# ScalarE takes the token normalisation and one rounding step of a transformer block's token stage

## What was changed

- ScalarE computes `x + neg_mean` and then multiplies by `rstd` (`normalise_x`), two passes per tile, two tiles ahead; VectorE's `x_chain` starts at step 2. VectorE forms `neg_mean` with the variances.
- Step 8 of `h_chain`, `max(hr, 1.5) * 2^22`, becomes `relu(2^22 * hr - 1.5 * 2^22)` on ScalarE (`floor_h`); steps 9 and 10 add the missing `1.5 * 2^22` back in a three-operand instruction.
- VectorE's subtraction `rest_of_qk` moves from behind step 6 to the place of step 8.
- ScalarE's loop over the tiles is cut at other places, so that the waits for `rstd` come ahead of the tiles that need it.

```diff
+            def normalise_x(s, i):
+                if not isinstance(s, int) or s >= 2:
+                    act.wait_ge(xn_turned, s - 1)
+                    act.wait_ge(x_step, (s - 1) * X_DVE)
+                nc.scalar.activation(xn[i], x_all[:, ds(s * E, E)], ACT.Identity, bias=neg_mean[:, ds(s, 1)]).then_inc(x_centred, 1)
+                act.wait_ge(x_centred, s + 1)
+                nc.scalar.activation(xn[i], xn[i], ACT.Copy, scale=rstd[:, ds(s, 1)]).then_inc(xn_ready, 1)
...
+            def floor_h(s):
+                act.wait_ge(h_step, s * H_DVE + FLOORED - 1)
+                nc.scalar.activation(hr, hr, ACT.Relu, bias=floor_bias[:], scale=ROUNDER).then_inc(h_floored, 1)
...
-            def tile_step(s, i, stored, before=True, this=True, after=True):
+            def tile_step(s, i, stored, before=True, this=True, after=True, floor=True, ahead=True):
                 if before:
                     copy_hq(s - 2)
+                if floor:
+                    floor_h(s - 1)
                 if after:
                     copy_xn(s + 1)
                 if this:
                     middle_of_qk(s, i)
                     silu_of(s)
+                if ahead:
+                    normalise_x(s + 2, i)
                 if after:
                     copy_xq_v_qk(s + 1, 1 - i, stored)
...
             def x_chain(s, i, step):
-                if step == 1:
-                    if not isinstance(s, int) or s >= 2:
-                        dve.wait_ge(xn_turned, s - 1)
-                    ins = V.tensor_scalar(xn[i], x_all[:, ds(s * E, E)], mean_var[:, ds(2 * s, 1)], rstd[:, ds(s, 1)],
-                                          ALU.subtract, ALU.mult)
+                if step == X_FIRST:
+                    dve.wait_ge(xn_ready, s + 1)
...
+                elif step == FLOORED + 1:
+                    dve.wait_ge(h_floored, s + 1)
...
-                elif step == 8:
-                    ins = V.tensor_scalar(hr, hr, 1.5, ROUNDER, ALU.max, ALU.mult)
                 elif step == 9:
-                    ins = V.tensor_tensor(hw, hw, hr, ALU.add)
+                    ins = V.scalar_tensor_tensor(hw, hr, 1.5 * ROUNDER, hw, ALU.add, ALU.add)
                 elif step == 10:
-                    ins = V.tensor_tensor(hw, hr, hw, ALU.subtract)
+                    ins = V.scalar_tensor_tensor(hw, hr, 1.5 * ROUNDER, hw, ALU.add, ALU.subtract)
...
                 for step in range(1, CHAIN + 1):
-                    if this:
+                    if this and step != FLOORED:
                         h_chain(s, step)
-                    if after[1] and 2 <= step <= X_DVE:
+                    if after[1] and X_FIRST <= step <= X_LAST:
                         x_chain(s + 2, i, step)
-                    if after[0] and step == 6:
+                    if after[0] and step == FLOORED:
                         rest_of_qk(s + 1, 1 - i)
-                if after[2]:
-                    x_chain(s + 3, 1 - i, 1)
```

More of the change, by code:

```diff
@@ L52 @@
 W_CHAIN = CHAIN - 1
-X_DVE, X_POOL = 8, 3
+X_FIRST, X_LAST = 2, 8
+X_DVE, X_POOL = X_LAST - X_FIRST + 1, CHAIN - X_LAST
+FLOORED = 8
+H_DVE = CHAIN - 1
 HPU = 4
@@ L188, in block_kernel @@
         std = sb("std", [P, TILES])
+        neg_mean = sb("neg_mean", [P, TILES])
+        floor_bias = sb("floor_bias", [P, 1])
         x_small = [sb(f"x_small{i}", [P, 4, XB]) for i in range(2)]
@@ L269, in block_kernel @@
         x_step, x_late, h_step = sem("x_step"), sem("x_late"), sem("h_step")
+        bias_set, mean_ready, x_centred, xn_ready, h_floored = (sem(n) for n in ("bias_set", "mean_ready", "x_centred", "xn_ready", "h_floored"))
         xn_turned, xn_copied = sem("xn_turned"), sem("xn_copied")
@@ L449, in x_chain @@
             def x_chain(s, i, step):
-                if step == X_DVE + 1:
+                if step == X_LAST + 1:
                     pool.wait_ge(x_step, (s + 1) * X_DVE)
                 else:
-                    pool.wait_ge(x_late, s * X_POOL + step - 1 - X_DVE)
+                    pool.wait_ge(x_late, s * X_POOL + step - 1 - X_LAST)
                 if step == 9:
@@ L464, in x_chain @@
                 ins.then_inc(x_late, 1)
-            for step in range(X_DVE + 1, CHAIN + 1):
+            for step in range(X_LAST + 1, CHAIN + 1):
                 x_chain(0, 0, step)
@@ L609, in turn_xn @@
             def turn_xn(s, i):
-                pe.wait_ge(x_step, s * X_DVE + 1)
+                pe.wait_ge(xn_ready, s + 1)
                 if not isinstance(s, int) or s >= 1:
@@ L657, in up @@
                 if not isinstance(s, int) or s >= 1:
-                    pe.wait_ge(h_step, (s - 1) * CHAIN + 1)
+                    pe.wait_ge(h_step, (s - 1) * H_DVE + 1)
                 expand(up_ps, wu_t, up_done)
             def turn_hq(s):
-                pe.wait_ge(h_step, s * CHAIN + CHAIN)
+                pe.wait_ge(h_step, (s + 1) * H_DVE)
                 if not isinstance(s, int) or s >= 1:
@@ L811, in unit @@
                         done = after[h]
-            pe.wait_ge(h_step, (TILES - 1) * CHAIN + 1)
+            pe.wait_ge(h_step, (TILES - 1) * H_DVE + 1)
             pe.wait_ge(qk_rested, TILES)
@@ L883, in std_of @@
                 nc.scalar.activation(std[:, LN_PARTS[i]], rstd[:, LN_PARTS[i]], ACT.Sqrt).then_inc(std_done, 1)
-            std_of(0)
+            def normalise_x(s, i):
[5 more added lines that the diff above has]
+                nc.scalar.activation(xn[i], xn[i], ACT.Copy, scale=rstd[:, ds(s, 1)]).then_inc(xn_ready, 1)
+            std_of(0)
+            act.wait_ge(bias_set, 1)
+            act.wait_ge(mean_ready, 1)
+            act.wait_ge(rstd_ready, 1)
+            for i in range(2):
+                normalise_x(i, i)
             for m in range(3):
@@ L919, in silu_of @@
                 if not isinstance(s, int) or s >= 1:
-                    act.wait_ge(h_step, (s - 1) * CHAIN + 1)
+                    act.wait_ge(h_step, (s - 1) * H_DVE + 1)
                 act.wait_ge(gate_done, s + 1)
                 nc.scalar.activation(silu, gate_ps[:, 0:HIDDEN], ACT.Silu).then_inc(silu_done, 1)
+            def floor_h(s):
+                act.wait_ge(h_step, s * H_DVE + FLOORED - 1)
+                nc.scalar.activation(hr, hr, ACT.Relu, bias=floor_bias[:], scale=ROUNDER).then_inc(h_floored, 1)
             def copy_hq(s):
@@ L936, in tile_step @@
                     silu_of(s)
+                if ahead:
+                    normalise_x(s + 2, i)
                 if after:
                     copy_xq_v_qk(s + 1, 1 - i, stored)
-            tile_step(-1, 1, 0, before=False, this=False)
+            tile_step(-1, 1, 0, before=False, this=False, floor=False, ahead=False)
             std_of(1)
-            tile_step(0, 0, 0, before=False)
+            act.wait_ge(rstd_ready, 2)
+            tile_step(0, 0, 0, before=False, floor=False)
             tile_step(1, 1, 1, before=False)
@@ L952, in _ @@
             std_of(2)
-            with act.Fori(5, TILES // 2 - 1) as k:
+            tile_step(11, 1, 6)
+            act.wait_ge(rstd_ready, 3)
+            tile_step(12, 0, 6)
+            with act.Fori(6, TILES // 2 - 2) as k:
                 tile_step(2 * k + 1, 1, k + 1)
                 tile_step(2 * k + 2, 0, k + 1)
-            tile_step(TILES - 1, 1, 0, after=False)
-            tile_step(TILES, 0, 0, this=False, after=False)
-            tile_step(TILES + 1, 1, 0, this=False, after=False)
+            tile_step(TILES - 3, 1, TILES // 2 - 1)
+            tile_step(TILES - 2, 0, TILES // 2 - 1, ahead=False)
+            tile_step(TILES - 1, 1, 0, after=False, ahead=False)
+            tile_step(TILES, 0, 0, this=False, after=False, ahead=False)
+            tile_step(TILES + 1, 1, 0, this=False, after=False, floor=False, ahead=False)
             def exps(n, step):
@@ L1037, in _ @@
             V.memset(hq[:, HIDDEN:HC * P], 0.0).then_inc(pads_set, 1)
+            V.memset(floor_bias[:], -1.5 * ROUNDER).then_inc(bias_set, 1)
             V.memset(chunk_max[:], -3.0e38)
@@ L1052, in variances @@
                                 ALU.add).then_inc(var_ready, 1)
+                V.tensor_scalar(neg_mean[:, lo:hi], mean_var[:, 2 * lo:2 * hi].rearrange("p (t c) -> p t c", c=2)[:, :, 0], -1.0, None,
+                                ALU.mult).then_inc(mean_ready, 1)
             def layernorm(i):
@@ L1066, in x_chain @@
                 top, up, neg, inv = (x_small[i][:, r, :] for r in range(4))
-                if step == 1:
-                    if not isinstance(s, int) or s >= 2:
-                        dve.wait_ge(xn_turned, s - 1)
-                    ins = V.tensor_scalar(xn[i], x_all[:, ds(s * E, E)], mean_var[:, ds(2 * s, 1)], rstd[:, ds(s, 1)],
-                                          ALU.subtract, ALU.mult)
+                if step == X_FIRST:
+                    dve.wait_ge(xn_ready, s + 1)
                 else:
-                    dve.wait_ge(x_step, s * X_DVE + step - 1)
```

(18 more changed lines are left out.)

## The program it belongs to

```python
# x: (2, 2048, 256) float32; 4096 tokens, 16 heads of 16, hidden width 704
def fp4_quant_dequant(x):                 # blocks of 16 along the last axis
    scale = max(max(abs(block)) / 6, 1e-12)
    q = _GRID[searchsorted(_MID, abs(block / scale))] * sign(block) * scale
def fp4_linear(x, w):
    return fp4_quant_dequant(x) @ fp4_quant_dequant(w).T

xn = (x - mean(x)) / sqrt(var(x) + 1e-5)
q, k, v = xn @ (W + lora).T               # one each, LoRA of rank 8
attn = softmax(q k^T / 4 + alibi + causal mask) v @ Wp.T
h = silu(fp4_linear(xn, w_gate)) * fp4_linear(xn, w_up)
out = x + attn + fp4_linear(h, w_down)
```

## The kernel as it stood

| what | value |
|---|---|
| time, median of 3 runs | 1403.73 us (1400.96 to 1406.45) |
| span of the profiled execution | 1394.3 us |
| TensorE (PE) busy | 1317.6 us, 95% |
| VectorE (DVE) busy | 1150.4 us, 83% |
| ScalarE (ACT) busy | 785.8 us, 56% |
| GpSimd (POOL) busy | 227.2 us, 16% |
| mean granted TensorE clock | 0.974 of full speed |

### One profiled run, no edit

How to read it: one execution, slowest core, us unless ns; L and a number is a source line. 1 busy time by engine, 2 the same in 40 slices (tenths; PEclk the granted TensorE clock), 3 DMA queues, 4 the chain that set the end, 5 groups by cost and what they waited for, 6 DMA issues and landing times.

```text
span 1394.3 us, 28407 instructions
## 1 busy us (share of the span) xinstructions
PE 1317.6 (95%) x8036; PEld 656.5 (47%) x8036; DVE 1150.4 (83%) x2737; ACT 785.8 (56%) x1684; POOL 227.2 (16%) x314
## 2 busy tenths in 40 slices
PE   6799999799997999999999999999999999999998
PEld 4577777577773333333333333343333333334337
DVE  8989999699998899678978969887878987898603
ACT  1333354254431466666666766676667667666782
POOL 5534344244440000000000000000000000000002
PEclk9999999899997799999999999999999999999999
DMA  6011113711127000160070070043025007000003
GB/s 214 12 36 34 34 34 65 99 34 34 34 45 94 1 2 2 20 76 2 2 95 2 2 92 6 2 59 37 3 33 65 2 2 95 2 2 2 2 1 120
DMA packets 71595, 52.22 MB, mean 37 GB/s; under 512 B 53823, under 2 KB 64855, under 8 KB 71471
## 3 DMA queue, kind: packets, MB, share of 16 engines
q1 hardware_dynamic: 71470, 50.69, 21.6%
HBM read 33.51 MB, written 16.78 MB: 36 GB/s over the span
## 4 chain that ended last, share of the span: by engine, by line
PE 66%; issue 11%; DVE 9%; DMA 6%; POOL 4%; ACT 2%; SPq 0%; DVEq 0%; POOLq 0%; ACTq 0%
PE bank L785 18%; PE bank L737 17%; PE bank L766 15%; PE bank L646 5%; DMA arena<-neg_rows 4%; PE bank L675 3%; DVE chunk_max L1210 3%; PE bank L851 2%; PE bank L639 2%; DMA qk_scratch<-arena 2%; DVE bank L1216 2%; POOL arena L456 2%; PE bank L769 2%; POOL arena L481 1%; PE bank L632 1%
## 5 line engine op out<-in xcount | busy, mean ns | idle before, releaser
L968 ACT ACTIVATE arena<-bank 128x512 f32<-128x512 f32 (+3 forms) x1280 | 592.6, 543 | 302.4 <-PE bank L766 151.1
L1210 DVE TENSOR_REDUCE chunk_max<-bank 128x1 f32<-128x512 f32 x768 | 503.8, 686 | 62.1 <-PE bank L737 56.2
L737 PE MATMUL bank<-arena 99*128 99x512 bf16 (+3 forms) x1280 | 451.5, 361 | 12.3 <-DVE chunk_max L1216 7.8
L766 PE MATMUL bank<-arena 102*128 102x512 bf16 (+3 forms) x1280 | 412.0, 353 | 15.0 <-DMA arena<-neg_rows 9.4
L785 PE MATMUL bank<-arena 128*32 128x512 f32 (+3 forms) x2560 | 303.4, 546 | 1.3 <-ACT o_t L978 1.2
L737 PEld LDWEIGHTS bank<-arena 99*128 99x128 bf16 x1280 | 121.8, 98 | 357.5 <-DVE chunk_max L1210 179.4
L1216 DVE CUSTOM_DVE_ANT_0 bank<-bank,mask_row 128x128 f32<-128x128 f32 (+3 forms) x512 | 249.4, 498 | 28.7 <-PE bank L737 25.1
L766 PEld LDWEIGHTS bank<-arena 102*128 102x128 bf16 x1280 | 125.4, 99 | 106.7 <-ACT arena L968 37.6
L519 POOL CAST neg_parts<-neg_max 128x16 bf16<-128x16 f32 x32 | 8.1, 254 | 828.5 <-DVE neg_max L1226 828.5
L769 PE MATMUL bank<-mask_col,ident_b 128*128 128x128 bf16 x512 | 105.9, 222 | 0.2
L675 PE MATMUL bank<-wd_t,arena 128*128 128x256 f32 x384 | 92.1, 389 | 11.0 <-ACT arena L927 11.0
(11 more groups left out here) (120 smaller groups left out, 1276.8 us busy)
## 6 DMA issues: line engine op xcount, KB each, us to landing
arena<-qk_scratch SPq DMA_DIRECT2D x96, 256.0 KB
qk_scratch<-arena SPq DMA_DIRECT2D x96, 128.0 KB, 1.9
out_dram<-x_all SPq DMA_DIRECT2D x8, 512.0 KB, 2.9
x_all<-in_L_attn_x_dram SPq DMA_DIRECT2D x1, 2304.0 KB, 13.9
x_all<-in_L_attn_x_dram SPq DMA_DIRECT2D x1, 1536.0 KB, 10.3
arena<-neg_rows SPq DMA_DIRECT2D x96, 4.0 KB
arena<-alibi_dram SPq DMA_DIRECT2D x8, 96.0 KB
arena<-in_L_ffn_w_down_dram SPq DMA_DIRECT2D x1, 704.0 KB, 11.5
```

Source lines behind the costliest of these rows:

```text
L737: nc.tensor.matmul(ring_ps[slot][:, 0:keys], q_t[i][0:ROWS_MAX, h, t * P:(t + 1) * P], k_t[i][0:ROWS_MAX, h, c * GROUP:c * GROUP + keys], ...
L766: last = nc.tensor.matmul(score_ps[h][:, off:GROUP], k_t[i][0:ROWS_EXP, h, kb * P:(kb + 1) * P], q_t[i][0:ROWS_EXP, h, g * GROUP + off:(g ...
L968: nc.scalar.activation(probs[step % 2][:, h, off:GROUP], score_ps[h][:, off:GROUP], ACT.Exp).then_inc(exped, 1)
L1210: V.tensor_reduce(dst, ring_ps[slot][:, 0:keys], AX.X, ALU.max).then_inc(ring_taken, 1)
```

## A guess before measuring

In the token stage TensorE was taken as the limit in most tiles, with VectorE also near it beside the layer norm sums. 1403.7 - 3.0 - 1.2 (start) + 0.3 (last tile) = 1399.8 us; predicted 1400 us, range 1393 to 1407.

## On the chip

Run time stayed within half a per cent, down by 0.38%.

The changed kernel takes 1396.58 us (median, 1389.80 to 1399.93) against 1401.73 us of the kernel before on the same chip: a ratio of 0.9962, 95% interval 0.9949 to 0.9976. The medians differ by 5.15 us; the interval stands for about 3.4 to 7.1 us.

What follows compares the result with a forecast made beforehand.

Steps and rivals of the forecast that it cites:

- Where TensorE is the limit a shorter VectorE chain buys nothing.: Most of the token stage: TensorE busy all 35.00 us between 350 and 385 us, VectorE 33.16, so no gain there.
- 1.23 us less per tile gives back about 3.0 of the 3.3 us that TensorE misses.: Token stage, 105 to 210 us, where VectorE also does later tiles' layer norm sums: about 3.0 us won.
- Both removed instructions were counted alike, 706 and 523 ns.: VectorE's work per tile: normalisation 706 ns and flooring step 523 ns removed, together 1.23 us.
- At the start the removed 1.2 us count once.: Start of the token stage: TensorE waits 5.62 us for GpSimd's quantised tokens, which hang on VectorE's chain; 1.2 us won.
- At the last tile about 0.3 us are lost.: Last tile: nothing fills the wait for ScalarE, 0.76 us in place of 0.52; with handing over about 0.3 us more.
- The two sums keep their length.: VectorE's two sums that become three-operand instructions should take as long as before.
- The way to a slower kernel, ScalarE's order or new table loads,: Flooring or normalising behind a wait or table load puts 0.76 us on the path in most of 32 tiles: near 1425 us.

## Review

### Why the prediction was right, and where a term was off

Forecast was 1400 us from 1403.73 us, 3.7 us less; measured were 5.15 us less (1401.73 to 1396.58 us, ratio 0.9962, 0.9949 to 0.9976). The size is right and so is the main mechanism; that the sum comes as close as it does is in part luck, since its two largest misses have opposite signs: the six tiles beside the layer norm sums gave 1.8 us more than foreseen, and the passage into the attention stage took 2.2 us more.

The main cause is VectorE's normalisation moved to ScalarE, in the six tiles in which VectorE also formed the layer norm sums and was itself the limit. Between the turning of tile 6 and of tile 12 TensorE needed 71.25 us before and 66.44 us after; with the normalisation alone moved it needed 67.18 us. With two idle instructions put back on VectorE there alone (520 and 1243 ns, where 523 and 706 had been removed) it needed 71.95 us, and the kernel's time returned to that of before (ratio 0.9999, 0.9982 to 1.0015). The same instructions put back in 18 later tiles, 22.7 us of VectorE's work, cost 0.26 us and left the ratio at 0.9962. The time of the six tiles is thus explained. The kernel's time is not wholly: with the normalisation alone moved it did not fall (ratio 1.0017, 0.9997 to 1.0037), and in that kernel's trace the attention stage behind is 6.6 us longer.

- **"Where TensorE is the limit a shorter VectorE chain buys nothing."** Right: those tiles keep TensorE's 11.07 us, and with idle instructions of VectorE put into them the ratio is that of the changed kernel, 0.9962.
- **"1.23 us less per tile gives back about 3.0 of the 3.3 us that TensorE misses."** The mechanism was right, the size too small: 4.81 us. TensorE's gaps, from which the 3.3 us were summed, are not the whole loss: over the six tiles its busy time itself was 67.95 us before and 66.44 us after for the same matmuls, presumably because part of a wait is shown inside a matmul, whose end is modelled. The period of the tiles against the undisturbed 11.07 us gives the right term, 71.25 less 66.44 us.
- **Both removed instructions were counted alike, 706 and 523 ns.** They were not worth the same. With the normalisation alone moved the six tiles fell to 67.18 us; with the flooring and the order moved and the normalisation left on VectorE they stayed at 71.47 us. The order is what costs there: with VectorE's subtraction alone moved the six tiles took 73.61 us, as the normalisation, now beside another GpSimd instruction, took 1242 ns in place of 706. From these 73.61 us the flooring takes off 2.14 us and the normalisation 7.17 us. What the flooring is worth in the old order was not run.
- **"At the start the removed 1.2 us count once."** The size fits this pair of traces (1.29 us), but the runs do not bear it out. Tile 2 was turned at 65.40 us before and at 65.38 and 65.74 us in two kernels with the same start; at 64.11 us after and at 64.84 and 64.92 us in two kernels with the changed start. With the subtraction alone moved it came at 64.38 us, with the normalisation alone at 65.64, with both at 65.23 and 65.20 us. By tile 6 the kernels with the old start (115.76, 114.33, 115.54 us) and those with the changed one (114.38, 115.20, 115.27 us) overlap. What the start is worth, and by which part of the change, stays open.
- **"At the last tile about 0.3 us are lost."** The wait for the flooring did cost 0.34 us there, TensorE's wait growing from 2.81 to 3.15 us; in all four kernels with the flooring on ScalarE it is 3.15 or 3.16 us, in the other seven 2.80 or 2.81. Not foreseen was what follows: the granted clock at 0.55 and 0.59 in the next 12 us, where it had been 0.77 and 0.94, and 2.1 us more lost. That is not shown to come from the change. The passage from tile 31 to the first scores took 57.10 us before and 59.58 after, but also 58.36 and 58.35 us in two kernels whose token stage is that of before, and 58.42 with the order alone moved.
- **"The two sums keep their length."** Right: in the same place the plain addition takes 1038 ns and the three-operand one 1040.
- **The way to a slower kernel, ScalarE's order or new table loads,** did not occur, although the flooring took 883 ns and not the 757 assumed. Table loads even fell, from 24 to 5; they fell in every kernel with the normalisation on ScalarE and its loop cut elsewhere, and stayed at 24 with the flooring alone.

At the first scores of the attention stage the sum of all this is 3.41 us in the traces. That is at the edge of the measured interval (about 3.4 to 7.1 us), and it is itself loose: kernels with the token stage of before reached the first scores at 465.54, 464.05 and 466.37 us, the changed kernel at 462.13 and, with the idle instructions in its late tiles, at 463.34 us. The other 1.7 us of the 5.15 are not explained. The attention stage, whose code the change does not touch, took 928.8 us in the trace before and 930.2 after, so this pair of traces does not show them there; with the normalisation alone moved it took 935.4 us. Each figure is of one execution, and executions of the changed kernel alone range from 1389.80 to 1399.93 us.

In that stage stand halts for which the profile shows no cause: with the normalisation alone moved TensorE has 6.9 us of them, in the trace of before none. ScalarE's stand at the first exponentials behind the jump of that stage's loop, TensorE's at that jump or about 6 us behind it, while the next q and k rows are loaded. The Trainium skill's "Runtime: NRT & Kernel Launch", section "Instruction fetch mechanics", says that a taken branch to code outside the engine's instruction window halts it until the code is fetched; the place of ScalarE's halts, 2.75 and 3.01 us at the jumps in the changed kernel, agrees with this. Lengthening ScalarE's program by increments that do nothing made two such halts appear (5.5 us) and, at another length, made the kernel slower by 0.29% (0.07 to 0.51%), so the place of code counts. But ScalarE's halts fall where it waits for TensorE anyway (2.48 us in a kernel without them), and what makes the stage short or long is open.

### What to carry to other kernels

Look for the tiles in which the second engine has extra work: an engine at 95% in the average tile can be the limit in a few, and there an instruction moved off it is worth nearly its full length (here 4.07 us for six of 706 ns), while in the tiles where another engine is the limit it is worth nothing. Size such a loss by the period between two like events, not by the gaps in an engine's row. And below half a per cent, compare the traces between common events, and look at the same stretch in a kernel that differs only elsewhere: the six tiles repeated within 0.1 us, while the first scores moved by up to 1.5 us with the token stage unchanged. A change in one stage can also shift the code of a later one, and the time then tells of both.

### What the runs showed that was not expected

- VectorE's normalisation, one instruction over 256 columns from SBUF, took 706 ns in its old place and 1242 ns beside GpSimd's subtraction of 512 columns. That subtraction itself went from 1203 to 1801 ns in the new order, also where the normalisation had left VectorE. The order of independent instructions on two engines changed the lengths of both.
- 86 semaphore increments that nothing waits for, in ScalarE's program before the token stage, made a kernel of 1400 us slower by 0.29% (0.07 to 0.51%), with the same 71.24 us for the six tiles; 102 did not (0.9999).
